# Up products in float32 with standing weights, and each tile's expert weights loaded into a ring of six

## The edit

The up products run in float32 with the weights standing and the rows moving, so the hidden features come out across partitions and need no turning before the down products. The biases become per-partition columns, computed once per sequence by eight small products and given to ScalarE's activations, which now run on 128 columns each. Up and down weights of one expert lie together in memory (6 KB in each of 128 partitions); SyncE reads the tile map and loads them for every tile, 768 KB, into a ring of six, each load waiting until the down products six tiles earlier are done. The first six loads are issued before the first rows. The split of weights and rows, the transposes of the hidden rows and their copies are gone. Scatter and ownership writes of the second sequence move by a tile or more.

```diff
+W_RING, EW = 6, 2 * F + FT * D
+ROWS_LOAD, OWNER_LOAD, RESULTS_LOAD = 15, 19, 22
-SCATTER_AFTER, OWN_AFTER = 3, (3, 4, 5, 6)
+SCATTER_AFTER, OWN_AFTER = 4, (3, 5, 7, 9)
...
# SyncE
-            for n in range(2 * NE):
-                if n >= 2:
-                    sp.wait_ge(S["split_done"], n - 1)
-                sp.dma_start(w_raw[:, n % 2, :], A["Wig"][SPLIT_ORDER[n // 2]][:, n % 2, :]).then_inc(w_loaded[n % 2], 16)
-            sp.wait_ge(S["xst_ready"], NB * XT)
-            for n in range(4):
-                sp.dma_start(wo_all[:, own, :, :], ...).then_inc(S["wo_loaded"], 16)
+            def load_weights(n):
+                if n >= W_RING:
+                    sp.wait_ge(S["down_ready"], n - W_RING + 1)
+                sp.dma_start(w_ring[:, n % W_RING, :],
+                             A["experts"].rearrange("e p w -> (e p) w")[bass.ds(places_of[n] * P, P), :]).then_inc(w_loaded[n % W_RING], 16)
+            sp.wait_ge(S["xpv_ready"], QT * XOB)
+            sp.wait_ge(S["bias_split"], 1)
+            places_of = load_places(0)      # waits for tiles_ready
+            for n in range(W_RING):
+                load_weights(n)
             load_rows(0)
             load_owners(0)
-            sp.wait_ge(S["xpv_ready"], NT * XOB)
-            load_rows(1)
-            load_owners(1)
-            load_results(0)
+            for n in range(W_RING, TILES):
+                if n == GT:
+                    places_of = places_of + load_places(1)
+                load_weights(n)
+                if n == ROWS_LOAD:
+                    load_rows(1)
+                if n == OWNER_LOAD:
+                    load_owners(1)
+                if n == RESULTS_LOAD:
+                    load_results(0)
...
# ScalarE, activations(n)
-                nc.scalar.activation(gelu[:, n % 2, :], bank[UP_BANK[n % 2][0]], ACT.Gelu).then_inc(S["gelu_done"], 1)
+                for f in range(FT):
+                    ins = nc.scalar.activation(gelu[:, n % 2, own], bank[UP_BANK[n % 2][0]][:, own], ACT.Gelu,
+                                               bias=bias_cols[:, b, f, t:t + 1])
+                ins.then_inc(S["gelu_done"], 1)
...              # the same for tanh; copy_hidden(n), split_high(n) and VectorE's split_low(n), low_rows(n) go
# TensorE, up(n)
-                    nc.tensor.matmul(to, select[0:96, b, t:t + 1].broadcast_to([96, P]), expert_rows[:, m * F:(m + 1) * F],
-                                     start=True, stop=False)
-                    for part, half in ((0, 0), (0, 1), (1, 0)):
-                        ins = nc.tensor.matmul(to, rows_T[:, n % 2, half, :],
-                                               w_flat[:, bass.ds(at + (part * NE * 2 * F + m * F), F)],
-                                               start=False, stop=(part == 1))
+                    for f in range(FT):
+                        ins = nc.tensor.matmul(to[:, f * P:(f + 1) * P], w_ring[:, n % W_RING, m * F + f * P:m * F + (f + 1) * P],
+                                               rows_T[:, n % 2, :], start=True, stop=True)
...
-            def turn_hidden(n):
-                for f in range(FT):
-                    ins = nc.tensor.transpose(bank[HIDDEN_BANK][:, f * P:(f + 1) * P], hidden[:, n % 2, f * P:(f + 1) * P], ident)
...
# TensorE, down(n)
-                    ins = nc.tensor.matmul(home[:, 0:D], hidden_T[:, n % 2, f, :],
-                                           wo_flat[:, bass.ds(places_of[n] * (FT * D) + f * D, D)],
+                    ins = nc.tensor.matmul(home[:, 0:D], hidden[:, n % 2, f * P:(f + 1) * P],
+                                           w_ring[:, n % W_RING, 2 * F + f * D:2 * F + (f + 1) * D],
```

More of the change, by code:

```diff
@@ L70 @@
 LOGITS_AT = 14
-SPLIT_AT, GATES_AT = (2, 3, 9, 10), 17
+GATES_AT = 17
 QT_CHUNKS = QT * XCH
@@ L82 @@
 UP_BANK = [(0, 3), (4, 5)]
-HIDDEN_BANK, ROWS_T_BANK, DOWN_BANK = 1, 2, [6, 7]
+ROWS_T_BANK, DOWN_BANK = 2, [6, 7]
 Z_RING = 4
-SPLIT_ORDER = list(range(3, NE)) + [0, 1, 2]
-LOGITS_TILE, PICK_TILES, SLOTS_TILE, TILE_MAP_TILE = 2, (3, 4), 5, 6
-SCATTER_AFTER, OWN_AFTER = 3, (3, 4, 5, 6)
+W_RING, EW = 6, 2 * F + FT * D
+ROWS_LOAD, OWNER_LOAD, RESULTS_LOAD = 15, 19, 22
+LOGITS_TILE, PICK_TILES, SLOTS_TILE, TILE_MAP_TILE, BIAS_TILE = 2, (3, 4), 5, 6, 8
+SCATTER_AFTER, OWN_AFTER = 4, (3, 5, 7, 9)
 BETA_TILES = [(9, 10, 11, 12), (18, 19, 20, 21)]
@@ L252, in decoder_layer @@
         hidden = sb("hidden", [P, 2, F])
-        hidden_T = sb("hidden_T", [P, 2, FT, P])
+        bias_cols = sb("bias_cols", [P, NB, 2 * FT, GT])
+        sb("bias_end", [P, 2 * F - NB * 2 * FT * GT])
         late_rows = sb("late_rows", [P, GT, D])
@@ L279, in decoder_layer @@
         sb("last_values", [P, VW])
-        w_all = sb("w_all", [P, 2, NE, 2, F], F32R)
-        wo_all = sb("wo_all", [P, NE, FT, D])
-        rows_T = sb("rows_T", [P, 2, 2, P], F32R)
+        w_ring = sb("w_ring", [P, W_RING, EW])
+        sb("w_end", [P, 2 * NE * 2 * F - W_RING * EW])
+        sb("wo_end", [P, NE * FT * D])
+        rows_T = sb("rows_T", [P, 2, P])
+        sb("rows_end", [P, 2 * P])
         first_rows = sb("first_rows", [P, GT, D])
@@ L330, in decoder_layer @@
             "loaded_x", "loaded_x1", "loaded_cross", "loaded_wq", "loaded_wv", "loaded_const", "loaded_attn",
-            "loaded_tok", "ind_loaded", "wo_loaded", "bias_loaded", "slots_zeroed",
+            "loaded_tok", "ind_loaded", "bias_loaded", "slots_zeroed",
             "pads_ready", "consts_ready", "zeroed", "homes_zeroed", "written0", "written1",
@@ L340, in decoder_layer @@
             "xneg_done", "xrows_ready", "xrows_copied", "xst_ready", "xexp_done", "xpv_ready", "xnorm_done",
[L341 to L344, removed]
+            "xtr_ready", "xtr_copied", "xproj_ready", "x2_ready", "x2T_ready", "x2T_copied", "bias_ready", "bias_copied",
+            "up_ready", "gelu_done", "tanh_done", "hidden_done", "down_ready", "logits_ready",
+            "gate_exp_in", "gate_exp", "both_ready", "prefix_ready", "slots_ready", "tiles_ready", "xT_ready", "xT_copied",
+            "rest_ready", "z_ready", "gatesT_ready", "gatesT_copied", "beta_ready", "beta_added", "bias_split", "ids_loaded", "owners_filled",
             "squared", "squares_summed", "x1_counted", "x1_rooted", "pool_step", "proj_added", "final_scales",
@@ L349, in decoder_layer @@
         shift_loaded = [sem(f"shift_loaded{n}") for n in range(4)]
-        w_loaded = [sem(f"w_loaded{n}") for n in range(2)]
+        w_loaded = [sem(f"w_loaded{n}") for n in range(W_RING)]
         z_stored = [sem(f"z_stored{n}") for n in range(Z_RING)]
@@ L426, in beta_home, with bias_home @@
             return bank[ROWS_T_BANK][:, 2 * D + D * (t % 2):2 * D + D * (t % 2 + 1)]
+        def bias_home(b):
+            at = TB - 2 * FT * GT if b else D
+            return (bank[ROWS_T_BANK] if b else bank[0])[:, at:at + 2 * FT * GT]
         def logits_home(b):
@@ L570, in load_results, with load_places @@
                                  results[b][k * TB:(k + 1) * TB, :].rearrange("(t p) w -> p t w", p=P)).then_inc(taken_in[b], 16)
+            def load_places(b):
+                sp.wait_ge(S["tiles_ready"], b + 1)
+                words = [nc.sync.value_load(tile_map[0:1, b, n:n + 1], min_val=0, max_val=NE ** DIGITS - 1) for n in range(2)]
+                return [words[t // DIGITS] // NE ** (t % DIGITS) % NE for t in range(GT)]
+            def load_weights(n):
[8 more added lines that the diff above has]
+                load_weights(n)
             load_rows(0)
             load_owners(0)
-            sp.wait_ge(S["xpv_ready"], NT * XOB)
-            load_rows(1)
-            load_owners(1)
-            load_results(0)
+            for n in range(W_RING, TILES):
[8 more added lines that the diff above has]
+                    load_results(0)
             to = out.rearrange("(n p) d -> p n d", p=P)
@@ L695, in copy_outputs, with copy_bias @@
                                    bank[6 + half].rearrange("p (k t) -> p k t", k=4)).then_inc(S["xtr_copied"], 1)
[L697 to L703, removed]
+            def copy_bias(b):
+                home = bias_home(b).rearrange("p (c t) -> p c t", t=GT)
+                act.wait_ge(S["bias_ready"], b + 1)
+                nc.scalar.copy(bias_cols[:, b, 0:FT, :], home[:, 0:FT, :])
+                nc.scalar.mul(bias_cols[:, b, FT:2 * FT, :], home[:, FT:2 * FT, :], 0.5).then_inc(S["bias_copied"], 1)
             def gate_exponentials(b):
@@ L726, in _ @@
                         copy_x2T(0)
-                    if b == 1 and k in SPLIT_AT:
-                        split_high(6 + SPLIT_AT.index(k))
                     if b == 1 and k == GATES_AT:
@@ L731, in _, with copy_rows_T @@
                 for t in range(QT - 1):
-                    if b:
-                        split_high(10 + 2 * t)
-                        split_high(11 + 2 * t)
+                    if b and t == 1:
+                        copy_bias(0)
                     copy_outputs(QT * b + t)
-                    if b == 0:
```

(101 more changed lines are left out.)

29 lines of the change are left out of this document (1 added, 28 removed).

## What the kernel has to compute

```python
probs = softmax(xf @ Wr + br);  topw, topi = top_k(probs, 2);  topw = topw / sum(topw)
def expert(xf):          # F = 512 hidden features
    h = gelu(xf @ Wi_e + bi_e) * sigmoid(xf @ Wg_e + bg_e)
    r = xf + (h @ Wo_e + bo_e)
    return layer_norm(r) * g_e + b_e
out = sum over the two chosen experts of topw * expert(xf);  x = layer_norm(x + out)
```

## The kernel as it stood

| | before |
|---|---|
| median of 3 runs | 454.35 us (453.15 to 455.64) |
| profiled execution, its time and its span | 453.06 us, 451.3 us |
| TensorE matmul, busy | 405.1 us (90%) |
| TensorE weight load, busy | 311.2 us (69%) |
| VectorE, busy | 305.9 us (68%) |
| ScalarE, busy | 219.9 us (49%) |
| GpSimd, busy | 137.9 us (31%) |
| memory read, written | 17.94 MB, 9.75 MB |
| chain that ended last | TensorE 69%, VectorE 17%, DMA 5%, ScalarE 4% |

### One profiled run, no edit

How to read it: one execution, slowest core, us unless ns; L and a number is a source line. 1 busy time by engine, 2 the same in 40 slices (tenths; PEclk the granted TensorE clock), 3 DMA queues, 4 the chain that set the end, 5 groups by cost and what they waited for, 6 DMA issues and landing times.

```text
span 451.3 us, 9426 instructions
## 1 busy us (share of the span) xinstructions
PE 405.1 (90%) x3520; PEld 311.2 (69%) x3520; DVE 305.9 (68%) x794; ACT 219.9 (49%) x423; POOL 137.9 (31%) x202
## 2 busy tenths in 40 slices
PE   6798999999999989999999899995899999999920
PEld 3565666666666667656999677995677888788720
DVE  7489888878788786744767365631578556557936
ACT  3732775766656657356122364231574555555500
POOL 8100424464456252100000000670013775222240
PEclk9899999999999999999999999998998999999985
DMA  5881153221011000300011120298000131200020
GB/s 151 251 257 36 54 124 120 60 89 39 26 28 39 12 2 2 106 1 1 0 34 61 46 79 17 89 180 145 4 7 25 63 88 5 56 14 9 16 76 23
DMA packets 40619, 27.51 MB, mean 61 GB/s; under 512 B 10754, under 2 KB 37487, under 8 KB 40576
## 3 DMA queue, kind: packets, MB, share of 16 engines
q1 hardware_dynamic: 38032, 24.39, 20.7%
q0 software_dynamic: 1984, 2.13, 1.5%
q10 hardware_dynamic: 560, 0.40, 0.4%
HBM read 17.94 MB, written 9.75 MB: 61 GB/s over the span
## 4 chain that ended last, share of the span: by engine, by line
PE 69%; DVE 17%; DMA 5%; ACT 4%; issue 3%; SPq 1%; POOLq 0%; POOL 0%; DVEq 0%; ACTq 0%
PE bank L1553 8%; DVE neg_max L1057 8%; PE duo L1505 7%; PE bank L1538 5%; PE bank L1896 4%; PE bank L1792 4%; PE duo L1865 4%; PE duo L1792 3%; DMA first_rows<-slots 3%; PE bank L1865 3%; PE duo L1709 3%; PE duo L1509 2%; PE duo L1655 2%; PE duo L1878 2%; PE bank L1470 2%
## 5 line engine op out<-in xcount | busy, mean ns | idle before, releaser
L677 ACT ACTIVATE probs<-bank 128x512 f32<-128x512 f32 x160 | 87.7, 599 | 47.6 <-PE bank L1538 46.7
L1057 DVE TENSOR_REDUCE neg_max<-duo 128x2 f32<-128x1024 f32 (+2 forms) x96 | 96.6, 1036 | 12.7 <-PE duo L1509 12.5
L869 POOL TENSOR_SCALAR_AFFINE_SELECT probs<-probs 128x512 f32<-128x512 f32 x64 | 40.6, 638 | 97.9 <-ACT probs L677 97.8
L902 POOL DMA_INDIRECT results<-z,owner x30 | 30.5, 1015 | 79.7 <-DVE z L1286 76.6
L889 POOL DMA_INDIRECT slots<-x_both,slots_i x16 | 16.6, 1040 | 105.2 <-DVE slots_i L1244 100.6
L1553 PE MATMUL bank<-probs,v_now 128*32 128x128 f32 (+2 forms) x896 | 41.3, 322 | 0.0
L1271 DVE SCALAR_TENSOR_TENSOR hidden<-gate,gelu 128x512 f32<-128x512 f32 x30 | 20.7, 692 | 24.4 <-ACT gate L755 24.2
L1153 DVE TENSOR_REDUCE xneg<-duo 128x3 f32<-128x462 f32 (+1 forms) x48 | 26.8, 581 | 13.9 <-PE duo L1657 13.6
L1553 PEld LDWEIGHTS bank<-probs,v_now 128*32 128x32 f32 x896 | 23.8, 109 | 12.2 <-issue 6.2
L1896 PE MATMUL bank<-wo_all,hidden_T 128*128 x240 | 32.1, 277 | 0.0
L1865 PE MATMUL duo<-w_all,rows_T 128*128 x90 | 30.8, 471 | 0.0
(11 more groups left out here) (259 smaller groups left out, 864.3 us busy)
## 6 DMA issues: line engine op xcount, KB each, us to landing
v_all<-in_Wig SPq DMA_DIRECT2D x16, 256.0 KB, 2.9
stacks<-scratch SPq DMA_DIRECT2D x16, 128.0 KB, 2.2
wo_all<-in_Wo_e SPq DMA_DIRECT2D x4, 512.0 KB, 11.7
slots<-x SPq DMA_DIRECT2D x2, 960.0 KB, 5.0
scratch<-early SPq DMA_DIRECT2D x6, 256.0 KB, 3.6
gathered<-results SPq DMA_DIRECT2D x4, 260.0 KB, 3.3
scratch<-x SPq DMA_DIRECT2D x4, 256.0 KB, 2.4
x_both<-scratch SPq DMA_DIRECT2D x32, 32.0 KB, 1.8
```

The source lines that it names most:

```text
L677: nc.scalar.activation(to, source, ACT.Exp).then_inc(S["exp_done"], 1)
L869: nc.gpsimd.affine_select(out=blocks, in_=blocks, compare_op=ALU.is_ge, fill=0.0, base=0, pattern=[[0, QT], [1, P]], channel_multiplier=-1 ...
L902: nc.gpsimd.indirect_dma_start(results[b], bass.IndirectOffsetOnAxis(owner[:, b, t:t + 1], 0), z[:, n % Z_RING, :], None, bounds_check=2 * ...
L1057: nc.vector.tensor_reduce(neg_max[:, s % 2, heads[0]:heads[-1] + 1, qt], source, AX.X, ALU.max, negate=True).then_inc(S["slot_free"], 1)
```

## Timing with the edit

New time over old: 1.0158, so slower.

The kernel took 460.81 us (median of 4 runs, 459.58 to 464.48) against 454.87 us before: a ratio of 1.0158, 95% interval 1.0120 to 1.0196. It became slower, where 436 us had been forecast. Some executions of a kernel fall into a slower state, so the ratios here are of the faster executions alone and are not quotients of the medians (that quotient is 1.013 here).

What follows compares the result with a forecast made beforehand. The prediction took TensorE to bound the expert stage, with ScalarE becoming its equal. From 454 us it took 8 us for steady tiles and 10 us for earlier rows: 436 us, range 424 to 450.

Steps and rivals of the forecast that it cites:

- the 14.34 us of the first rows: Start of the chain: the first tiles' rows took 14.34 us, queued behind 2 MB of down weights in 512-byte pieces.
- transfers priced as a rate: Weight loads per tile: 786,432 bytes take 2.96 us at the best slice's 266 GB/s, barely below the period.
- larger pieces: Weight loads in 6 KB pieces, which should help the transfers; no separate size given.
- Its own way to the slower side: Loads sustain about 200 GB/s, 3.9 us a tile, 12 us more; start only 6 us earlier: 460 us; slower 0.14.
- the steady tile: Expert stage: TensorE needs about 2.9 us a tile, against 3.4 us before; 3.1 us with ScalarE coupled.
- An activation with a bias column: ScalarE, 128 columns: about 375 ns alone; eight come to 2.4 us, with rows' copy and waits about 2.9 us.
- The coupling of both engines: Expert stage: TensorE and ScalarE, each about 2.9 us a tile, taken together as 3.1 us.
- The steady gain: Expert stage: 27 tiles each 0.3 us shorter, 8 us less.
- The earlier rows: Start: six loads of 768 KB go before the first rows, starting earlier in 6 KB pieces; rows some 10 us earlier.

## Review

### Why the prediction was wrong

**The main cause.** The change made the expert weights just-in-time transfers, and between tiles 13 and 21 they and the rows came late, for two reasons that work together. The first are the ownership writes: GpSimd stores, for each slot of a tile, 4 bytes that say which result row it belongs to, eight transfers of 128 words for each sequence. The kernel before has them as well. Beside them the weight transfers moved about half as much in the same time. In a kernel whose weight loads stood behind no other wait, with eight result buffers and an early scatter of the rows into their slots, the time was 457.2 us (1.003 of the kernel before) with the second sequence's eight ownership transfers and 444.4 us (0.978) without. From 360 to 380 us the weights moved 2.80 MB with them and 5.17 MB without, since about one weight packet in six took over 0.7 us with them and one in 37 without; the median packet took 0.23 us in both. Second, in the change as made, the weights stand in SyncE's queue behind loads that wait for those writes and for the scatter: with only a third of the weights' bytes but these waits kept, the kernel still took 456.8 us, and tile 20 alone 10.5 us. Moving the waits away alone, or cutting the weights' bytes alone, left the time at 1.00 to 1.01 of the kernel before. Both together gave 0.982 in two executions, and 452.6 and 453.1 us in two others, so that step is shown less firmly.

**The sign was in the trace before.** The second sequence's writes cost nothing that shows in the kernel before, since no weights moved beside them: its transfer engines were busy 0.24 of the stretch from 360 to 381 us, against 0.97 at 212 GB/s after the change. The first sequence's writes, issued from 294 us on, did fall beside a load. The 512-byte pieces of the down weights and first rows took 29 ns on the mean from 294 to 298 us and 68 ns from 298 to 304 us, when the writes moved, with a median of 27 ns in both. So the 14.34 us of the first rows, which the forecast put down to 2 MB of down weights ahead of them, held slowed packets as well. The change also lets the first sequence's writes wait until the first rows have landed (one line of it, which the diff above leaves out); there, from 298 to 306 us, pieces of 512 bytes took 31 ns on the mean and none over 0.12 us.

**The wrong step: transfers priced as a rate.** The forecast set 786,432 bytes a tile at the best slice's 266 GB/s, 2.96 us, beside the tile's 3.1 us, took larger pieces for help, and so put the weight loads at nothing in its sum. They cost 15.5 us: the 18 tiles from 6 to 24 took 73.1 us after the change and 57.6 us where, without the ownership writes and the waits, nothing stalled. A rate was not short in general: from 403 to 418 us the changed kernel moved 279 GB/s with TensorE busy all the time, and without the writes 321 GB/s from 360 to 380 us. What the forecast did not ask is which other transfers fall into the same time, and what SyncE must wait for between two weight loads. Its own way to the slower side named 460 us, which is what came out, but by luck: it added 12 us for 200 GB/s and 3.9 us at every tile, beside row loads and stores, and took off 6 us at the start. Measured were about 200 GB/s for one stretch of some 20 us, beside the ownership writes, 7.6 us more in the 18 tiles and 1.2 us less at the start.

**The clock added to each wait.** After waits of 2.87 us (for rows) and 5.12 us (for weights) sixteen records of the up products took 3.62 and 3.75 us in place of 1.95 us: 3.5 us in all. The granted clock shows it in a window of the kernel after (start and end, length, busy us and count of TensorE's products, its weight loads, VectorE, ScalarE and GpSimd, then granted clock, share of the transfer engines, GB/s; 0.50 is the lower of TensorE's two levels, 1.2 GHz):

```profile
399.40:403.20 3.80, 3.80 (x17) 3.58 (x17) 0.00 (x0) 1.16 (x5) 0.98 (x1) 0.50 0.99 368
```

**Right: the steady tile.** TensorE alone was put at 2.9 us a tile and measured 2.90 us (3.40 before). An activation with a bias column was put at 375 ns and eight of them at 2.4 us; they measured 368 ns for gelu and 1.14 to 1.16 us for each four, 2.3 us in all. The coupling of both engines, for which 0.2 us had been added, cost nothing.

**Wrong size: how many tiles can gain, and the start.** The steady gain was counted as 0.3 us for 27 tiles, 8 us. After tile 24 the first sequence's results are combined on VectorE, and tile 24 to the end took 42.1 us before, 42.2 us after and 42.5 us without the ownership writes. So only the 18 tiles from 6 to 24 gain, but each 0.44 us: 65.5 us before, 57.6 us without stalls. That this 7.9 us equals the forecast's 8 us is luck, two errors that cancel. The earlier rows were counted as 10 us. They did land 9.0 us earlier (304.8 us against 313.8), but TensorE had waited only 4.2 us for them, and cross attention now kept it until 312.5 us. The first gelu came 4.0 us earlier (315.04 us against 319.07), and by tile 6 only 1.2 us were left, since TensorE then waited longer for the second sequence's normalised rows (3.1 us against 2.0) and for its routing (4.0 us against 1.9). In the profiled executions the sum is thus 451.3 us, 1.2 less to tile 6, 7.6 more to tile 24 and 0.1 more behind it: 457.8 us. Without stalls this design took 444 us, inside the forecast's range but 8 us above its 436 us.

**What stays open.** The ownership writes were not left out with the waits still in SyncE's queue, so the 15.5 us aren't divided between waits and slowed transfers; one of the two waits is for the writes themselves and would go with them, the other, for the scatter, would not. That the writes lengthen other queues' packets is shown, the mechanism is not. The Trainium skill (DMA: Bandwidth & Descriptors, Specifications) gives 512 B as the smallest transfer at line rate and says that below it the engine does a read-modify-write; no run here tells that from another way in which many words of one small table get in each other's way.

### What to carry to other kernels

Before data that stood on chip is turned into loads for each step, list for each stretch what else the transfer engines do there, the smallest writes first, and what the issuing queue waits for between two such loads; the average of GB/s hides both. A gain per tile counts only for the tiles at which that engine sets the pace: here 18 of 30. A transfer's time on the chain is worth no more than the wait that it causes on the engine behind it: here 4.2 us of 14.34. Small scattered writes cost little as long as nothing waits for a transfer beside them. Where something does, take them out of that stretch: moving them a few tiles earlier only gave back the loss here (455.7 and 457.5 us), leaving them out gave the gain (444.4 us); joining them into fewer, larger writes was not tried.

### What was not expected of the hardware

- Eight transfers of 128 words of 4 bytes, some 4 KB, went with a rise of the mean time of SyncE's 6 KB packets from 0.28 to 0.51 us over 20 us, with rows in small pieces in both. The median stayed at 0.23 us; some packets of 0.7 to 3.5 us made the difference. Beside indirect writes of 512-byte rows in the same kernel the mean was 0.32 us.
- These writes landed late too: with the writes moved earlier, SyncE was free to issue the owner load at 391.44 us, 12.5 us after the last was issued.
- SyncE's instruction that issues a weight load took 0.33 us in the median, but 1.84 and 2.30 us for two that were issued behind the owner load between 393 and 400 us. In the kernel before, the load of the first rows, issued behind the down weights, took 6.22 us.
